# Local attention: the row shifted by a token, by transfers instead of matmuls

**Profiler page.** One profiled execution on the slowest core, in us unless ns is written; L12 is line 12 of the kernel. 1 busy time (PEld: TensorE's weight loads), 2 busy tenths in 40 slices (PEclk: granted clock), 3 DMA queues, 4 the chain that ended last, 5 costly groups with the idle time before them and its releaser, 6 DMA issues. The chain is left out here.

```text
span 6062.1 us, 121575 instructions
## 1 busy us (share of the span) xinstructions
PE 5372.5 (89%) x41154; PEld 3794.5 (63%) x41154; DVE 4241.2 (70%) x16112; ACT 3913.4 (65%) x11510; POOL 2700.1 (45%) x2578
## 2 busy tenths in 40 slices
PE   7885699999999999997489999999999999697989
PEld 5674366666666666665256666666666666464678
DVE  4453688888888888885378888788888887454522
ACT  2211588888888888884178888888888888222333
POOL 0000556556565565652166656566565665230000
PEclk9996799999999999998599999999999999697999
DMA  0000000000000000000000000000000000000000
GB/s 11 22 1 3 22 1 12 9 12 9 1 15 6 12 9 12 8 1 4 21 1 7 10 6 12 9 12 9 4 13 6 12 8 1 5 2 4 2 29 8
DMA packets 30964, 53.45 MB, mean 9 GB/s; under 512 B 7688, under 2 KB 17168, under 8 KB 29712
## 3 DMA queue, kind: packets, MB, share of 16 engines
q1 hardware_dynamic: 30352, 45.66, 2.4%
HBM read 44.60 MB, written 1.05 MB: 8 GB/s over the span
## 5 line engine op out<-in xcount | busy, mean ns | idle before, releaser
L1784 PE MATMUL bank<-wA,next_rowT 128*128 128x512 f32 x2304 | 1213.7, 629 | 194.6 <-DVE turnB L2129 73.1
L1983 ACT ACTIVATE pairs<-pairs,negmax 128x128 f32<-128x128 f32 (+1 forms) x3072 | 1236.8, 418 | 18.6 <-DVE negmax L2090 17.5
L1960 POOL TENSOR_TENSOR turnA<-raw,ropes 128x512 f32<-128x512 f32 x768 | 968.7, 1271 | 169.3 <-ACT raw L2007 140.4
L2090 DVE CUSTOM_DVE_ANT_0 pairs<-bank,bands,big 128x128 f32<-128x128 f32 (+1 forms) x3072 | 941.7, 364 | 64.6 <-PE bank L1716 61.0
L1967 POOL TENSOR_TENSOR qk<-turnA,turnB 128x512 f32<-128x512 f32 x768 | 975.8, 1271 | 0.0
L1944 POOL COPY spread<-recip 128x256 f32<-128x256 f32 x768 | 305.3, 398 | 1257.8 <-DVE recip L2099 1251.4
L1784 PEld LDWEIGHTS bank<-wA,next_rowT 128*128 128x128 f32 x2304 | 369.6, 190 | 676.7 <-DVE turnB L2129 294.3
L1990 ACT ACTIVATE pairsT<-bank 128x512 f32<-128x512 f32 x768 | 465.9, 607 | 302.2 <-PE bank L1729 301.9
L1983 ACT ACTIVATION_READ_ACCUMULATOR pairs<-pairs,negmax 128x1 f32 x3072 | 625.0, 203 | 0.0
L285 POOL TENSOR_TENSOR rstd<-vareps,neg_half 128x2 f32<-128x2 f32 x56 | 39.0, 696 | 1292.4 <-DVE vareps L256 892.7
L2129 DVE TENSOR_TENSOR turnB<-bank,ropes 128x512 f32<-128x512 f32 x768 | 523.1, 681 | 0.0
(11 more groups left out here) (306 smaller groups left out, 11272.8 us busy)
## 6 DMA issues: line engine op xcount, KB each, us to landing
wA<-in_wt_wqkv SPq DMA_DIRECT2D x72, 256.0 KB, 2.8
wB<-in_wt_wo SPq DMA_DIRECT2D x12, 512.0 KB, 3.5
wC<-in_wt_w SPq DMA_DIRECT2D x12, 341.0 KB, 2.9
wD<-in_wt_w SPq DMA_DIRECT2D x12, 192.0 KB, 2.4
big<-in_e_up SPq DMA_DIRECT2D x1, 2048.0 KB
big<-in_e_down SPq DMA_DIRECT2D x1, 2048.0 KB
scl<-in_wt_scales SPq DMA_DIRECT2D x12, 128.0 KB, 3.1
X<-in_x SPq DMA_DIRECT2D x8, 128.0 KB, 2.5
```

Source lines behind the costliest of these rows:

```text
L1784: pe.matmul(side_bank(i)[:, :], c.next_rowT[:, t * P:(t + 1) * P], wqkv[:, k * 512:(k + 1) * 512], start=True, stop=True).then_inc(s.chunk ...
L1960: g.tensor_tensor(c.turnA[:, m % 2, :].rearrange("p (h d) -> p h d", h=8), c.raw[:, m % 4, :].rearrange("p (h d) -> p h d", h=8), cos, ALU ...
L1983: last = a.activation(tile, tile, ACT.Exp, scale=-1.0, bias=c.negmax[:, 2 * p + side, t:t + 1], accum_out=c.pair_sums[:, p % 4, t, side:si ...
L2090: last = v.tensor_tensor_reduce(c.pairs[:, 2 * (p % 4) + side, AT[t]:AT[t] + SPAN[t]], c.bank[side][:, AT[t]:AT[t] + SPAN[t]], c.bands[:, ...
```

**Timings so far.**

| | before |
|---|---|
| median of 3 runs | 6058.27 us (6057.07 to 6066.74) |
| span of the profiled execution | 6062.1 us |
| TensorE matmul busy, whole span | 5372.5 us (89%) |
| VectorE busy | 4241.2 us (70%) |
| ScalarE busy | 3913.4 us (65%) |
| GpSimd busy | 2700.1 us (45%) |
| first transformer, from 740 to 2850 us | TensorE 1975.49, VectorE 1703.39, ScalarE 1704.34, GpSimd 1223.19 us |
| second transformer, from 3150 to 5250 us | TensorE 1952.15, VectorE 1680.51, ScalarE 1675.43, GpSimd 1207.59 us |
| granted TensorE clock there | 0.99 in both |
| DMA, mean share there | 0.03 |

**Reference program.**

```python
def shift_tokens(t):
    a, s = jnp.split(t, 2, -1)
    s = jnp.pad(s, ((0, 0), (1, 0), (0, 0)))[:, :-1]
    return jnp.concatenate([a, s], -1)

def ffn_layer(x, g, bln, W1, b1, W2, b2):
    mu = x.mean(-1, keepdims=True)
    var = ((x - mu) ** 2).mean(-1, keepdims=True)
    xn = (x - mu) / jnp.sqrt(var + 1e-05) * g + bln
    hg = xn @ W1 + b1
    a, gate = jnp.split(hg, 2, -1)
    return a * jax.nn.gelu(gate, approximate=False) @ W2 + b2

for i in range(DEPTH):      # 6; 8 sequences, 16 heads of 64, window 32
    x = attn_layer(shift_tokens(x), Wqkv[i], q_scale[i], k_scale[i], Wo[i]) + x
    x = ffn_layer(shift_tokens(x), ln_g[i], ln_b[i], W1[i], b1[i], W2[i], b2[i]) + x
```

**Change tried.** Two tiles are added, `late_row` for the projections and `late_ff` for the feed-forward part. The sync engine's queue fills each by three SBUF-to-SBUF transfers from `Y`: the lower channels in place, the upper ones a partition further, and the one token that crosses from the first half to the second. The shift products are gone, and ScalarE's three copies are one. VectorE's statistics and normalisation read `late_ff` in SBUF; in both of them `tensor_scalar` has become `scalar_tensor_tensor`. The sync engine's program is rewritten so that the transfers stand between the loads of weights, window by window.

```diff
+    c.late_row = sb("late_row", [P, HALVES, D])
+    c.late_ff = sb("late_ff", [P, HALVES, D])
...
         def pe_xT(pe, q):
-            pe.wait_ge(s.ff_added, q - B + 1) if q - B >= T0 else None
+            pe.wait_ge(s.row_shifted, SHIFT_PARTS * (q + 1))
...
-                last = pe.transpose(ff_bank[:, t * P:(t + 1) * P], c.Y[:, half(q % B, t)], c.ident[:, :])
+                last = pe.transpose(ff_bank[:, t * P:(t + 1) * P], c.late_row[:, t, :], c.ident[:, :])
...
-        def pe_shift(pe, f):
-            pe.wait_ge(s.attn_added, f + 1)
...
-            for t in range(HALVES):
-                kept, moved = [ff_bank[:, t * D + n * hi:t * D + n * hi + hi] for n in range(2)]
-                pe.matmul(kept, c.ident[:, :], c.Y[:, bass.ds(b * ROW + t * D, hi)], start=True, stop=True,
-                          skip_group_check=True)
-                last = pe.matmul(moved, c.shift[:, :], c.Y[:, bass.ds(b * ROW + t * D + hi, hi)], start=True, stop=(t == 0),
-                                 skip_group_check=True)
-                if t == 1:
-                    last = pe.matmul(moved, c.carry[:, :], c.Y[:, bass.ds(b * ROW + hi, hi)], start=False, stop=True,
-                                     skip_group_check=True)
-            last.then_inc(s.shifted_in_psum, 1)
...
         def act_xT(a, q):
-            a.activation(c.next_rowT[0:hi, :], ff_bank[0:hi, 0:S], ACT.Identity)
-            a.activation(c.next_rowT[hi:D, 0:1], ff_bank[hi:D, 0:1], ACT.Copy, scale=0.0)
-            a.activation(c.next_rowT[hi:D, 1:S], ff_bank[hi:D, 0:S - 1], ACT.Identity).then_inc(s.xT_ready, 1)
+            a.activation(c.next_rowT[:, :], ff_bank[:, 0:S], ACT.Identity).then_inc(s.xT_ready, 1)
...
         def dve_ff_stats(v, f):
-            v.wait_ge(s.shifted_in_psum, f + 1)
+            v.wait_ge(s.ff_shifted, SHIFT_PARTS * (f + 1))
             for t in range(HALVES):
-                last = v.bn_stats(ff_stats[:, t, :], ff_bank[:, t * D:(t + 1) * D])
+                last = v.bn_stats(ff_stats[:, t, :], c.late_ff[:, t, :])
...
-            step.after(v.tensor_scalar(ss[:, ff_var], ff_mv[:, :, 1], LN_EPS, None, ALU.add), v)
+            step.after(v.scalar_tensor_tensor(out=ss[:, ff_var], in0=ff_mv[:, :, 1], scalar=LN_EPS, in1=zeros2, op0=ALU.add,
+                                              op1=ALU.add), v)
 
         def dve_ff_normalise(v, f, rstd):
             for t in range(HALVES):
-                last = v.tensor_scalar(c.xn[:, t, :], ff_bank[:, t * D:(t + 1) * D], ff_mv[:, t, 0:1],
-                                       rstd[:, t:t + 1], ALU.subtract, ALU.mult)
+                last = v.scalar_tensor_tensor(out=c.xn[:, t, :], in0=c.late_ff[:, t, :], scalar=ff_mv[:, t, 0:1],
+                                              in1=rstd[:, t:t + 1].broadcast_to((P, D)), op0=ALU.subtract, op1=ALU.mult)
...
+        def sp_shift(sp, b, out, done):
+            hi, src = D // 2, c.Y[:, row(b)].rearrange("p (t d) -> p t d", t=HALVES)
+            sp.dma_start(out[:, :, 0:hi], src[:, :, 0:hi]).then_inc(done, 16)
+            sp.dma_start(out[1:P, :, hi:D], src[0:P - 1, :, hi:D]).then_inc(done, 16)
+            sp.dma_start(out[0:1, 1, hi:D], src[P - 1:P, 0, hi:D]).then_inc(done, 16)
+
+        def sp_row(sp, q):
+            if q - B >= T0:
+                sp.wait_ge(s.ff_added, q - B + 1)
+            if q == T0:
+                sp.wait_ge(s.edges_zeroed, number + 1)
+            else:
+                sp.wait_ge(s.rowT_in_psum, q)
+            sp_shift(sp, q % B, c.late_row, s.row_shifted)
+
+        def sp_ff_row(sp, f):
+            sp.wait_ge(s.attn_added, f + 1)
+            if has_turn(f - 1):
+                sp.wait_ge(s.normed, f)
+            sp_shift(sp, f % B, c.late_ff, s.ff_shifted)
...
+        def sp_window(sp, T):
+            if T == T0:
+                sp_row(sp, T + 1)
+            if has_turn(T + 2):
+                sp_row(sp, T + 2)
+            if has_turn(T - 3) and T - 3 >= T0 + B - 1 and starts_layer(T - 2):
+                sp_last_weights(sp, T - 2)
+            if has_turn(T + 2) and starts_layer(T + 2):
+                sp_projections(sp, T + 2)
+            if T > T0 and starts_layer(T):
+                sp_out_weights(sp, T)
+            if has_turn(T - 1):
+                sp_ff_row(sp, T - 1)
+            if T - 1 > T0 and starts_layer(T - 1):
+                sp_ff_weights(sp, T - 1)
```

More of the change, by code:

```diff
@@ L1623 @@
 FIRST_KEY = (0, P - WINDOW)
+SHIFT_PARTS = 3 * 16
 TURNS = DEPTH * B
@@ L1635, in windowed_transformers @@
              "probs_ready", "probsT_in_psum", "probsT_ready", "prev_ready", "recip_ready", "spread_ready", "ctx_in_psum", "shares_ready", "ctx_ready",
-             "out_in_psum", "shifted_in_psum", "normed", "normedT_in_psum", "normedT_ready",
+             "out_in_psum", "edges_zeroed", "row_shifted", "ff_shifted", "normed", "normedT_in_psum", "normedT_ready",
              "gates_in_psum", "linear_in_psum", "gelu_ready", "hidden_ready", "ff_out_in_psum")
@@ L1644, in windowed_transformers @@
      s.probs_ready, s.probsT_in_psum, s.probsT_ready, s.prev_ready, s.recip_ready, s.spread_ready, s.ctx_in_psum, s.shares_ready, s.ctx_ready,
-     s.out_in_psum, s.shifted_in_psum, s.normed, s.normedT_in_psum, s.normedT_ready,
+     s.out_in_psum, s.edges_zeroed, s.row_shifted, s.ff_shifted, s.normed, s.normedT_in_psum, s.normedT_ready,
      s.gates_in_psum, s.linear_in_psum, s.gelu_ready, s.hidden_ready, s.ff_out_in_psum) = [sem(name + "_" + n) for n in names]
@@ L1667, in windowed_transformers @@
     ff_mv = c.big[:, at + 228:at + 232].rearrange("p (t k) -> p t k", t=HALVES)
-    at += 232
+    zeros2 = c.big[:, at + 232:at + 234]
+    at += 234
     assert at <= 2 * EXPERTS * 512
@@ L1821, in pe_out, with pe_turn_normed @@
             done.then_inc(s.out_in_psum, 1)
-        def pe_shift(pe, f):
-            pe.wait_ge(s.attn_added, f + 1)
+        def pe_turn_normed(pe, f):
+            pe.wait_ge(s.normed, f + 1)
             if has_turn(f - 1):
@@ L1829, in pe_shift @@
                 pe.wait_ge(s.xT_ready, f + 4)
-            hi, b = D // 2, f % B
-            for t in range(HALVES):
-                kept, moved = [ff_bank[:, t * D + n * hi:t * D + n * hi + hi] for n in range(2)]
-                pe.matmul(kept, c.ident[:, :], c.Y[:, bass.ds(b * ROW + t * D, hi)], start=True, stop=True,
-                          skip_group_check=True)
-                last = pe.matmul(moved, c.shift[:, :], c.Y[:, bass.ds(b * ROW + t * D + hi, hi)], start=True, stop=(t == 0),
-                                 skip_group_check=True)
-                if t == 1:
-                    last = pe.matmul(moved, c.carry[:, :], c.Y[:, bass.ds(b * ROW + hi, hi)], start=False, stop=True,
-                                     skip_group_check=True)
-            last.then_inc(s.shifted_in_psum, 1)
-        def pe_turn_normed(pe, f):
-            pe.wait_ge(s.normed, f + 1)
             for t in range(HALVES):
@@ L1908, in pe_window @@
                     pe_ff_out(pe, T - 3)
-                if p == 2 and has_turn(T - 2):
-                    pe_shift(pe, T - 2)
                 if p == 6 and has_turn(T - 2):
@@ L1926, in pe_tail @@
             pe_ff_out(pe, L - 2)
-            pe_shift(pe, L - 1)
             pe_out(pe, L, (s.attn_added, L))
@@ L1933, in pe_tail @@
                 pe_ff_out(pe, f)
-                if f < L:
-                    pe_shift(pe, f + 1)
         def pool_spread(g, T, p):
@@ L2017, in act_xT @@
         def act_xT(a, q):
-            hi = D // 2
             a.wait_ge(s.rowT_in_psum, q + 1)
-            a.activation(c.next_rowT[0:hi, :], ff_bank[0:hi, 0:S], ACT.Identity)
-            a.activation(c.next_rowT[hi:D, 0:1], ff_bank[hi:D, 0:1], ACT.Copy, scale=0.0)
-            a.activation(c.next_rowT[hi:D, 1:S], ff_bank[hi:D, 0:S - 1], ACT.Identity).then_inc(s.xT_ready, 1)
+            a.activation(c.next_rowT[:, :], ff_bank[:, 0:S], ACT.Identity).then_inc(s.xT_ready, 1)
         def act_normedT(a, f):
@@ new lines, in sp_ff_row, with sp_projections @@
+        def sp_ff_row(sp, f):
[3 more added lines that the diff above has]
+            sp_shift(sp, f % B, c.late_ff, s.ff_shifted)
+        def sp_projections(sp, q):
+            d = layer_of(q)
+            if q > T0:
+                sp.wait_ge(s.tables_ready, d)
+            sp.dma_start(c.scl[:, :, :].rearrange("p a b -> p (a b)"),
+                         w["scales"][d].partition_broadcast(P)).then_inc(s.scales_loaded, 16)
+            for k in WEIGHT_ORDER:
+                if q > T0:
+                    sp.wait_ge(s.chunk_in_psum, (q - 1) * N_CHUNKS + CHUNK_ORDER.index((1, k)) + 1)
+                sp.dma_start(wqkv[:, k * 512:(k + 1) * 512],
+                             w["wqkv"][d][:, k * 512:(k + 1) * 512]).then_inc(wqkv_loaded[k], 16)
@@ new lines, in sp_out_weights, with sp_ff_weights @@
+        def sp_out_weights(sp, T):
+            if T > T0:
+                sp.wait_ge(s.out_in_psum, T)
```

(27 more changed lines are left out.)

**Forecast.** Around the shift both TensorE and VectorE must lose time to shorten the turn. 1.17 us on both plus about 0.15, 1.3 x 96 = 125 us, less 15 at the edges, is 110 to 125: 5942 us, range 5900 to 5995.

**After the run.** The kernel now needs 1.4% more time.

The changed kernel takes 6142.55 us (median of 4 runs, 6138.74 to 6146.61), beside 6057.7 us for the kernel before on the same chip: a ratio of 1.0137, 95% interval 1.0124 to 1.015. It is slower by 85 us; 5942 us had been forecast.

What follows compares the result with a forecast made beforehand.

Steps and rivals of the forecast that it cites:

- a saving of 0.1 to 0.3 us: VectorE's statistics and normalisation each turn: reading SBUF instead of PSUM should save 0.1 to 0.3 us more.
- expect its three-operand substitute at about 0.2: 1.0 us saved: VectorE's variance operation on two elements: 1.24 us, read as waiting for GpSimd; its substitute should take about 0.2 us.
- 1.17 us on both engines: Each turn, TensorE loses its ten shift matmuls, 1.17 us; the sum counts 1.17 us on VectorE as well.
- ScalarE's 0.5 us: ScalarE copies the row once instead of three times: about 0.5 us sooner, in a slot where TensorE follows it.
- The 0.15 us that the sum adds for shorter waits: Each turn, about 0.15 us more saved from shorter waits around the work removed on TensorE and VectorE.
- The transfers stay hidden in a turn: Six added transfers a turn, asked for many microseconds ahead of their readers, should stay hidden within a turn.
- The terms at the edges: First row and last two of each of two calls: transfers not hidden, about 2.5 us each, 15 us in all.
- The strongest way to the other side: Late or queued small transfers delay VectorE's statistics over 1.5 us every turn: turn 0.3 us longer, 6090 us; slower 0.05.

**Why the prediction was wrong.**

**The main cause: the normalisation from SBUF waits for GpSimd.** Normalising is a pair of VectorE operations a turn. I had priced their move from PSUM to SBUF as a saving of 0.1 to 0.3 us, and no wait. Measured, the pair went from 0.73 to 1.50 us, because it starts 0.20 us after a GpSimd add of 1.28 us and its first operation cannot end before that add does. VectorE has no idle time in that part of the turn, so the turn grew by the same 0.77 us, from 44.64 to 45.41; 96 turns make 74 of the 85 us. With the normalisation alone put back to PSUM, and everything else of the change kept, the kernel took 6073.95 us beside 6061.35 us for the kernel before. With GpSimd's operations cut to one head of eight, the untouched normalisation fell from 769 to 347 ns. That is 0.12 us a pair less than the 406 ns from PSUM, so the saving that I had priced is there, but only while GpSimd does not hold the engine up. The Trainium skill, SBUF — State Buffer, section "SBUF: two separate sides", says that VectorE and GpSimd share a pair of SBUF ports as an exclusive lock: a VectorE operation in a mode that uses two ports, or one with two SBUF inputs beside a GpSimd operation that reads SBUF, waits for the end of a GpSimd one that got it first. The traces agree: VectorE's operation on two elements ends within 0.05 us of the end of GpSimd's add, and the normalisation from PSUM stays at 0.73 us beside the same add.

**The step that failed first: "expect its three-operand substitute at about 0.2: 1.0 us saved".** I had read correctly that the variance's `tensor_scalar` was waiting for GpSimd, but expected its substitute, `scalar_tensor_tensor`, not to wait. The substitute takes 1231 ns where the old one took 1219: it has two inputs in SBUF. The row that I had beside it, a `tensor_scalar` on 34 elements that takes 0.18 us just behind, came from a moment when GpSimd was idle, and so did every `scalar_tensor_tensor` of 0.20 us after it; none of them says what waits. The old form is short as well when nothing holds it up: at the end of a call, with GpSimd idle, it takes 0.17 us (at 2810.42 in the trace of the kernel before). To look at what GpSimd runs would also have priced the normalisation: its add is under way in slot 4 as well. The one-tensor form waits as well: with `tensor_scalar` put back, still reading SBUF, one took a mean of 735 ns in the same place and the kernel 6141.2 us. The Trainium skill, VectorE: DVE Perf Modes, section "What auto-detection actually checks", has this for ops that firmware enables for it: with a single source and the destination in SBUF, and their outermost non-unit dimensions both even or equal, the engine takes 2×_2P, a mode with both ports. The 735 ns agree with it.

**A saving there would have been smaller than its duration.** When, with the normalisation back in PSUM, the variance was moved by an operation that does not wait (a `tensor_reduce`, 0.15 us for 1.23, the 1e-5 left out), the kernel gained 19 us, from 6073.95 to 6054.88, in place of 100: the next instruction waited instead, 1.09 us for 0.18, until the same GpSimd add ended. The wait belongs to GpSimd's operation, not to the instruction that shows it.

**"1.17 us on both engines": TensorE's share was worth nothing.** The ten shift matmuls did go, 1.17 us a turn, but TensorE only comes sooner to its next wait for VectorE: before the second chunk of slot 3 it now idles 1.51 us, where it idled 0.40 us. That is 1.11 of the 1.17. ScalarE's 0.5 us went the same way: its next wait for TensorE grew from 0.40 to 0.84 us. While VectorE sets the turn this work is worth nothing: the kernel with the transfers unused, ten shift matmuls a turn and three copies on ScalarE took 6073.69 us; the one that brings the shifted row into PSUM by four matmuls, with one copy on ScalarE, took 6073.95 us. I had written that both engines must lose time for the turn to be shorter; the sum then rested on VectorE losing it too, and it did not. The 0.15 us that the sum adds for shorter waits has no row behind it, and the waits grew: the chunk matmuls idle 114.0 us in place of 61.0 from 1000 to 2500 us.

**What held.** The transfers stay hidden in a turn: with them running unused beside the old work a turn took 44.65 us. The terms at the edges, the first row and the last two of each call, were put at 15 us; that run is 12 us slower than the kernel before. The size came out by luck, since it was summed from landing times of 2.5 us, and these are not the cost. The weights of each call are asked for 7.2 us later, since the sync engine first waits for the zeroed edge and then spends 4.4 us to issue three transfers.

**The strongest way to the other side** was named as late transfers, at 6090 us. The time ended on that side, and beyond it, by another way, which was not among those named. 74 us for the normalisation and 12 for the edges give 86 us; 85 were measured. That leaves nothing for the granted TensorE clock, 0.98 in place of 0.99 in the transformers.

**What to carry to other kernels.**

Before moving a VectorE operand from PSUM to SBUF, look in the timeline at what GpSimd runs at that moment: here the source that is faster with GpSimd idle (347 ns for 406) cost 0.77 us a turn, on the engine that sets the turn. Not every operation on SBUF waits: `bn_stats` from SBUF took 282 ns and the `tensor_reduce` 0.15 us while GpSimd worked. A short VectorE operation that ends just when a GpSimd one ends is probably waiting for it, and to rewrite it gives back the wait only if no operation behind it waits in the same way. Compare a substitute's price only with rows taken while the other engine is in the same state, and count work taken from an engine as a gain only as far as the next wait of that engine allows.

**What the runs showed that I had not expected.**

The transfer of 256 bytes on a single partition holds the sync engine's queue for 2.79 us (median), while those of 64.0 and 63.5 KB hold it 0.65 and 0.71 us. It is always the third of its set, and no run tells its size, its single partition and its place apart. The wait for GpSimd can be far longer than the operation that waits: the one on two elements waited 1.07 us of its 1231 ns (it takes 161 with GpSimd's operations short). And the wait passes on: taken off one instruction, it was found on the next, 0.91 of 1.07 us.
